# Graph layer with scattered sums: shifted ring laps, a shorter lead of the late sums, one group's normalisation moved

**Profile.** One profiled execution on the slowest core, in us unless ns is written; L12 is line 12 of the kernel. 1 busy time (PEld: TensorE's weight loads), 2 busy tenths in 40 slices (PEclk: granted clock), 3 DMA queues, 4 the chain that ended last, 5 costly groups with the idle time before them and its releaser, 6 DMA issues. The chain is left out here.

```text
span 554.3 us, 12435 instructions
## 1 busy us (share of the span) xinstructions
PE 450.2 (81%) x3151; PEld 406.9 (73%) x3151; DVE 418.3 (75%) x1923; ACT 341.1 (62%) x1042; POOL 404.8 (73%) x424
## 2 busy tenths in 40 slices
PE   2034998899878879899987989879888988999893
PEld 1024887788777769788887989778777787888773
DVE  7888698799988948999849787556656655667666
ACT  1011377477666636777755778658676775777675
POOL 5777777777777777777777777777777777777740
PEclk9999999799999968999979999999999998999998
DMA  3632355465656565565644666565555555566552
GB/s 118 176 82 53 85 143 148 119 168 147 161 154 171 151 181 138 155 174 152 180 127 135 168 172 175 155 166 167 148 159 154 167 153 155 155 179 182 142 171 89
DMA packets 122819, 82.82 MB, mean 149 GB/s; under 512 B 15164, under 2 KB 115684, under 8 KB 122718
## 3 DMA queue, kind: packets, MB, share of 16 engines
q1 hardware_dynamic: 108958, 53.63, 34.2%
q0 software_dynamic: 13792, 28.41, 20.1%
HBM read 56.08 MB, written 26.71 MB: 149 GB/s over the span
## 5 line engine op out<-in xcount | busy, mean ns | idle before, releaser
L518 POOL DMA_INDIRECT ring<-in_x,chunk_src x391 | 381.3, 975 | 119.8 <-issue 86.9
L1078 ACT COPY sums_t<-bank 128x170 f32 x391 | 117.6, 301 | 156.0 <-PE bank L974 93.0
L969 PE MATMUL bank<-pick,ring 128*128 128x171 f32 (+1 forms) x782 | 148.9, 329 | 57.3 <-DMA ring<-in_x,chunk_src 44.8
L969 PEld LDWEIGHTS bank<-pick,ring 128*128 128x128 f32 x782 | 122.7, 201 | 70.9 <-DVE pick L770 38.7
L992 PE MATMUL bank<-wsum_t,x_t 128*128 128x128 f32 (+1 forms) x782 | 169.6, 300 | 0.0
L1105 ACT ACTIVATE result<-y,minus_mean,rstd 128x128 f32<-128x128 f32 x384 | 160.0, 481 | 2.0 <-DVE minus_mean L823 2.0
L993 PE MATMUL bank<-wn_t,sums_t 128*128 128x128 f32 (+1 forms) x782 | 156.3, 283 | 0.0
L780 DVE SCALAR_TENSOR_TENSOR y<-bank,x_in 128x384 f32<-128x384 f32 x131 | 72.6, 554 | 109.3 <-PE bank L993 97.0
L992 PEld LDWEIGHTS bank<-wsum_t,x_t 128*128 128x128 f32 (+1 forms) x782 | 122.3, 197 | 23.4 <-issue 23.3
L993 PEld LDWEIGHTS bank<-wn_t,sums_t 128*128 128x128 f32 (+1 forms) x782 | 123.4, 199 | 0.0
L770 DVE TENSOR_SCALAR pick<-columns,local 128x172 f32<-128x172 f32 x391 | 101.7, 315 | 0.2
(11 more groups left out here) (118 smaller groups left out, 169.9 us busy)
## 6 DMA issues: line engine op xcount, KB each, us to landing
x_in<-in_x SPq DMA_DIRECT2D x130, 192.0 KB
out<-result SPq DMA_DIRECT2D x130, 192.0 KB
ring<-in_x,chunk_src POOLq DMA_INDIRECT x391
degrees_t<-degrees_dram SPq DMA_DIRECT2D x130, 2.2 KB
dst_padded<-in_dst SPq DMA_DIRECT2D x1, 390.6 KB
src_padded<-in_src SPq DMA_DIRECT2D x1, 390.6 KB
edge_src<-in_src SPq DMA_DIRECT2D x1, 390.6 KB
edge_dst<-in_dst SPq DMA_DIRECT2D x1, 390.6 KB
```

Source lines behind the costliest of these rows:

```text
L518: nc.gpsimd.indirect_dma_start(ring[:, c % RING, :], None, x, bass.IndirectOffsetOnAxis(ap=chunk_src[:, c:c + 1], axis=0)).then_inc(gather ...
L969: ins = mm(into[:, frame:frame + SPAN + carried], ring[:, c % RING, :], pick[tau % DEEP][:, c % TRIO, 0:SPAN + carried], start=(c == 0), s ...
L1078: nc.scalar.copy(sums_t[:, bass.ds(at, SPAN)], bank_of(("sums", c // BANKFUL))[:, frame:frame + SPAN]).then_inc(sums_placed, 1)
```

**Starting point.**

| what | value |
|---|---|
| median of 3 runs (lowest, highest) | 557.92 us (557.14, 559.58) |
| the profiled execution's own time | 556.21 us |
| its span | 554.3 us |
| busy: TensorE matmul, weight load | 450.2 us (81%), 406.9 us (73%) |
| busy: VectorE, ScalarE, GpSimd | 418.3 (75%), 341.1 (62%), 404.8 us (73%) |
| gathers (L518) | 391, mean 975 ns, idle before them 119.8 us |
| granted TensorE clock, mean | 0.965 |

**Task.**

```python
h_self = x @ W_self.T + b_self
messages = x[src] @ W_neigh.T + b_neigh
h_neigh = segment_sum(messages, dst, num_segments=50000)
out = layernorm(x + relu(h_self + h_neigh), axis=-1)      # eps 1e-5
```

**Modification.** There are three edits. First, every address in the sums ring is shifted by 2,048 nodes, so that the laps end 2,048 nodes sooner: at nodes 2,048, 6,144, ... 47,104 in place of 4,096, 8,192, ... 49,152. The last lap so ends in group 122 and not in group 128. The number of laps stays 13. Second, `LATE_SUMS` goes from group 125 to group 105, and from there the sums are made up to what the next group needs; before, they ran a further bank of 3 chunks ahead up to group 124 and then only up to what the group itself needs. All 391 chunks are now summed before the products of group 127, not 128. Third, VectorE normalises groups 129 and 130; group 128 goes to ScalarE.

```diff
+FRONT = 2048
-LAPS = -(-NODES // LAP)
+LAPS = -(-(NODES + FRONT) // LAP)
...
-LATE_SUMS = TRIOS - 6
+LATE_SUMS = TRIOS - 26
...
-BY_VECTOR = TRIOS - 3
+BY_VECTOR = TRIOS - 2
...
 def sums_ahead(trio):
-    if trio >= BY_VECTOR:
+    if trio >= TRIOS - 4:
         return CHUNKS
     if trio >= LATE_SUMS:
-        return whole_banks(sums_needed(trio))
+        return whole_banks(sums_needed(trio + 1))
     return whole_banks(sums_needed(min(trio + (trio >= RAMP), TRIOS - 1)) + BANKFUL)
...
 def lap_joined_after(lap):
-    return chunks_starting_below(lap * LAP)
+    return chunks_starting_below(lap * LAP - FRONT)
...
-    joined_at = {(lap * LAP) // (P * TRIO): lap for lap in range(1, LAPS)}
+    joined_at = {(lap * LAP - FRONT) // (P * TRIO): lap for lap in range(1, LAPS)}
...
-    cleared_at = {lap_read_by(lap): lap for lap in range(LAPS - 1)}
+    cleared_at = {lap_read_by(lap): lap for lap in range(1, LAPS - 1)}
...
+            nc.gpsimd.memset(sums_t[:, FRONT:FRONT + MARGIN], 0.0).then_inc(sums_cleared, 1)
...
-                v.tensor_copy(offset_all[:, c0:c1], first_node[0:1, c0:c1])
+                v.tensor_scalar(offset_all[:, c0:c1], first_node[0:1, c0:c1], float(FRONT), None, ALU.add)
...
-                    at = (tau * TRIO + q) * P % LAP
+                    at = ((tau * TRIO + q) * P + FRONT) % LAP
```

More of the change, by code:

```diff
@@ L162, in lap_read_by @@
 def lap_read_by(lap):
-    return min(TRIOS - 1, (lap * LAP + MARGIN - 1) // (P * TRIO))
+    return min(TRIOS - 1, (lap * LAP - FRONT + MARGIN - 1) // (P * TRIO))
 def lap_reused_from(lap):
-    return -(-((lap + 1) * LAP - DRIFT - SPAN + 1) // P)
+    return -(-((lap + 1) * LAP - FRONT - DRIFT - SPAN + 1) // P)
 class Constants:
@@ L1065, in place_sums @@
                 if c == 0:
-                    act.wait_ge(sums_cleared, 2)
+                    act.wait_ge(sums_cleared, 3)
                 else:
@@ L1071, in place_sums @@
                         act.wait_ge(laps_joined, lap)
-                    if c == lap_reused_from(lap - 1):
-                        act.wait_ge(laps_cleared, lap)
+                    if lap > 1 and c == lap_reused_from(lap - 1):
+                        act.wait_ge(laps_cleared, lap - 1)
                 free_of = (P * c + DRIFT + SPAN - 1 - LAP) // (P * TRIO)
```

**Forecast.** GpSimd's gathers were taken to bound the kernel from about 35 us. In the tail, 4.0 us sooner plus 0.86 us off VectorE made 4.8 us; less 1.1 us, 3.7 us remained: 554.2 us, range 551.8 to 556.8 us.

**Effect.** New time over old: 0.9966, so close to no change.

| | before | after |
|---|---|---|
| median of 20 runs each (lowest, highest), us | 558.39 (557.14, 561.67) | 556.42 (554.62, 558.66) |
| ratio, 95% interval | | 0.9966 (0.9953 to 0.9978) |
| the profiled execution's own time, us | 556.21 | 555.48 |
| its span, us | 554.3 | 553.5 |
| last gather ends, us | 534.72 | 536.80 |

The ratio is 1.9 us of 558.4 us, with the interval 1.2 to 2.6 us. The kernel became faster, by about half of what was forecast.

What follows compares the result with a forecast made beforehand.

Steps and rivals of the forecast that it cites:

- The last lap join holds the tail up: Tail, 534.7 to 551.2 us: VectorE waits 1.57 us for the last join, delaying picks and products; afterwards no join is left there.
- The sums end a group earlier, so four groups' products follow without a wait: Tail: sums end before group 127's products; four products follow, ending at 543.0 us, 4.0 us sooner.
- The guess of 2 us: Tail: 2 us allowed from the end of the last gather's issue to the end of its sum, with no row behind it.
- The 1.1 us taken off: Deducted from the 4.8 us gain, since work TensorE did before the tail must be done earlier or later; 3.7 us remain.
- 0.86 us come off VectorE and go to ScalarE: Behind TensorE's end, VectorE takes 3.9 us; group 128's normalisation, 0.86 us, goes to ScalarE, raising the gain to 4.8 us.
- Nothing ever holds the gathers back, so their end stays: GpSimd's gathers from about 35 us: no idle time over 0.3 us before one; the last issue stays at 533.77 to 534.72 us.
- Joins in groups 112 and 122 fill the ring and cost perhaps 6 us: Opposing case: joins stop VectorE, then picks, then TensorE, 1.6 us each; the gather ring fills; end about 560.5 us.

**Why the prediction was wrong in its reason and its size.**

It forecast 554.2 us, 3.7 us less than the 557.92 us then known; the kernel became 1.9 us faster (ratio 0.9966, interval 0.9953 to 0.9978; medians of 20 runs 558.39 and 556.42 us). The direction was right, the reason given for it was wrong, and the size was about twice the measured one.

**The main cause.** The kernel became faster since the sums of the last groups run less far ahead of the products. GpSimd's gathers pace everything, one chunk in about 1.25 us, and TensorE runs the sums of a group and then its products in program order. With a bank of three chunks more in hand, the products of a group stood behind sums whose rows came 3.75 us (three gathers) later, though they needed none of them. The products so lagged behind the gathers, and the work was left to do when the gathers were over: the products of group 124 began 5.85 and 3.94 us before the end of the last gather in two traces of the kernel before, and 8.77 us before it in the changed kernel. There TensorE is done 9.26 us after the end of the last gather; before it was 12.25 us, and 13.56 us in the second trace. With the new lead of the sums as the only edit (old laps, three groups normalised by VectorE) the ratio was 0.9955 (0.9928 to 0.9982), as much as the whole change gave.

**"The last lap join holds the tail up": wrong, and the step that failed.** The prediction saw VectorE wait 1.57 us for the last join, build the last picks behind it, and TensorE resume late, and took the one for the cause of the other. With the laps shifted alone, so that none ends in the last groups, the ratio was 1.0007 (0.9987 to 1.0027), and TensorE still waited 1.20 and 0.57 us there. The releaser stood in the row that the prediction itself quoted: TensorE's wait of 1.21 us at 542.62 us is ended by ScalarE's copy of the sums, not by VectorE. The last picks (the 0/1 matrices) were built by 539.33 us, before TensorE reached the last sums at 539.82 us. One copy of ScalarE did wait 0.82 us for the join and the clearing of the margin behind it:

```profile
538.74 0.30 ACT L1078 COPY sums_t<-bank 128x170 f32 x1 [0.82 <-DVE sums_t L788]
```

It was done by 539.04 us, and the products that TensorE was making then had not waited for it. So the prediction counted as the price of the join what is the price of products that stand directly behind the sums they need.

**"The sums end a group earlier, so four groups' products follow without a wait": right in the trace, its worth in time not shown.** From the last sum's end to TensorE's end there were 6.16 us (546.06 - 539.90), against 6.25 foretold. The guess of 2 us from the last gather's end to the end of its sum was short: it took 3.1 us (539.90 - 536.80), since TensorE was first busy with the products of group 126, up to 538.18 us. The 1.1 us taken off for work that had to go elsewhere makes up for just that, so that the forecast for this stretch was 2.9 us less, and the two profiled executions show 2.99 us. Both figures were guesses, and that they fit so closely is luck. Nor was it foreseen which part of the new lead matters. The shorter lead in groups 105 to 124 alone, with the order of the last groups as before, measured 0.9954 (0.9937 to 0.9972) and in a second timing 0.9969 (0.9941 to 0.9998); from group 115 alone 0.9970 (0.9945 to 0.9995). The new order of the last groups alone measured 0.9989 (0.9970 to 1.0008), no difference that the times show, although in its one trace TensorE was done 9.95 us after the last gather's end. The prediction had counted the shorter lead mainly as a risk.

**"0.86 us come off VectorE and go to ScalarE": the term that was mis-sized.** The sum counted 0.86 us, and the traces show 0.01. From TensorE's end to VectorE's last result it took 3.88 us before and 3.87 us after. ScalarE and VectorE are in series for each of the last groups (statistics, square root, reciprocal, scaling), and ScalarE's normalisation of group 128, 1.25 us, now stands ahead of its square root for the last group. With three groups given back to VectorE in the changed kernel it was 4.08 us, and the ratio to before 0.9969 (0.9949 to 0.9990) in place of 0.9966: the third edit only makes up for some 0.2 us that the new order of the sums costs VectorE at the end. Without this term the forecast was 2.9 us, and 1.9 us were measured.

**"Nothing ever holds the gathers back, so their end stays": true of the trace that was read, not of the program.** The end of the last gather differs from run to run of the same program by more than the whole gain: 534.72 us in the first trace of the kernel before, 538.78 us in a second one, 536.3 to 539.4 us in all the others. In the second trace TensorE waited 8.42 us for a block of x at 208 us and then ran at half clock, and GpSimd waited for it, up to 2.16 us at once; five of the eleven traces have such a hold, of 0.6 to 2.2 us, all between 210 and 220 us. A single trace's span therefore says little on a change of this size. What is measured from the last gather on scatters less (12.25 and 13.56 us in the two traces of the kernel before).

**"Joins in groups 112 and 122 fill the ring and cost perhaps 6 us": did not come.** No gather after group 105 had more than about 0.3 us of idle time before it in any trace. (The time given for this case, 560.5 us, is not what its terms add up to: 557.9 + 6 - 3.7 = 560.2 us.)

**What stays open.** The profiled executions show 3.0 us less from the last gather on, and the times give 1.9 (1.2 to 2.6). The runs don't say where the rest is. Nor do they settle how the gain divides between the two parts of the new lead. One trace of each, without half clock, shows VectorE's last result 14.52 us after the last gather's end with the new order of the last groups alone and 14.81 us with the shorter lead alone, against 16.13 us before, two parts of about the same size; the times give the first part no gain that can be told from none and the second one 1.7 to 2.6 us. Three of eleven traces had TensorE at half clock within its last 30 us. With it the changed kernel, with VectorE's pass over the edge list done twice, took 12.35 us from the last gather's end to TensorE's, against 9.26. None was seen in the two traces of the kernel before; that is too few to say that the change has more of them. Nor do the times tell 1.9 us (the change) from 2.5 us (the new lead alone), so a small price of the lap shift, up to the 1.5 us that the interval of its own run allows, isn't excluded; a small gain from it, up to 0.7 us, isn't either.

**What to carry to other kernels.**

Where one stream paces a kernel, put ahead of each piece of work only so much of its input that the steps between (here ScalarE's copy) are hidden. Every item more that stands in front of it in program order is a delay by that stream's period, and it comes out as work left over when the stream ends. With nothing in hand the products here waited about 1 us for the copy; with the next group's sums in hand they waited for none. Before blaming a wait, read its releaser: an engine that waits nearby is not the cause unless the critical engine's own row names it. And measure a tail from the event that starts it, since its place in the span can scatter by more than the effect (4.06 us here, against 1.9 us); but let the times of many executions have the last word, as one trace's tail can promise a gain that they do not show (9.95 us in place of 12.25, at a ratio of 0.9989).

**What the runs showed of the hardware.**

- A gather of GpSimd takes 0.94 us alone. VectorE's pass over the edge list, operations of 0.98 us on 125x800 elements, lengthens it in a regular way: in all eleven traces a gather that began in an operation with two inputs took longer by what was left of that operation, less some 0.12 us (0.39 us left gave 1.21 us, 0.60 gave 1.42, 0.80 gave 1.61 or 1.62, and 0.90 gave 1.73). A gather that began in a reduction of the same size took 0.94 and 0.95 us, in the two traces where one did. Beside a predicated copy of 0.84 us with 0.62 us left it was 1.40 us. The long gathers near the start, of up to 1.86 us at 35 to 38 us, don't follow from this alone. Which gathers are met differs from run to run: the excess over 0.945 us in gathers longer than 1.1 us added up to between 6.2 and 10.1 us over the eleven traces.
- A wait of TensorE for a block of x of 1.2 to 8.4 us, ending at 205 to 209 us, with the granted clock at 0.50 behind it, went with a later wait of GpSimd for TensorE of 0.6 to 2.2 us in five traces; in a sixth, the changed kernel's, a wait of 1.41 us had none behind it, and there the clock was whole again from 205 us on.
- TensorE's granted clock fell to 1.2 GHz for some microseconds close to the end of three executions, each time during a wait of TensorE for rows of a gather or within 2 us behind it (1.43, 1.89 and 2.00 us). The kernel before had such a wait of 1.71 us in its second trace, and the clock stayed whole. In the changed kernel with the pass over the edge list done twice the wait was 1.89 us, and the products of one group then took 3.35 us in place of 1.87. The windows of that trace:

```profile
535.00:540.00 5.00, 3.11 (x15) 2.56 (x14) 2.49 (x13) 2.42 (x8) 3.27 (x4) 0.75 0.56 156
540.00:545.00 5.00, 5.00 (x25) 5.00 (x25) 1.63 (x9) 2.42 (x8) 0.00 (x0) 0.56 0.16 46
```
